# A four-layer graph network: two slots of one node tile summed in one PSUM bank before VectorE adds them

## The chip, the cores and the metric

The kernel runs on 1 core of one Trainium2 chip. The metric is the device time of one execution in microseconds (us), the median over runs. TensorE multiplies matrices into PSUM, VectorE (DVE) and ScalarE (ACT) work elementwise, GpSimd (POOL) here issues the gathers, SyncE (SP) issues plain transfers.

## The reference

A graph of 3125 nodes and 53125 edges, 256 features, goes through four attention layers. Each is, in short:

```python
h     = x @ W                                   # per head
e     = leaky_relu(a_src[src] + a_dst[dst])     # a score per edge and head
p     = exp(e - segment_max(e, dst)[dst])
out   = segment_sum(p * h[src], dst) / segment_sum(p, dst)
```

Layers 0 and 1 have 4 and 8 heads; layer 2 (4 heads) swaps the roles of source and destination; layer 3 runs two such convolutions (4 and 8 heads) and joins them by a last product. Each layer has its own norm, bias and residual.

## The kernel before

**Sorting.** The edges are sorted twice, by destination (`by_dst`, layers 0, 1, 3) and by source (`by_src`, layer 2). The sorted edges lie in *slots* of 128, one edge per partition; every slot belongs to one *node tile* of 128 nodes (25 tiles). `by_dst` has 464 slots, about 18 to a tile. `next_places` (from L371) counts slots per tile and packs the tile numbers of 4 slots into one integer of `tiles4` (L437 to L439); it is a block of its own, and its VectorE operations run one behind the other.

**The stream.** In each layer `stream_edges` walks over the slots in chunks of `CS`: 32 slots with 4 heads (layers 0 and 2), 16 in layers 1 and 3, so 15, 29, 14 and 29 chunks. All loops of it are unrolled, and every engine works through its list in the written order. For a slot:

- GpSimd gathers the 128 source rows from HBM by an indirect DMA (L1173), up to 96 slots ahead (48 in layer 3).
- The softmax weights of a chunk come from the *chain* of the chunk before: VectorE's `score` (L1381 to L1394, which waits for the chunk's gathered rows), `largest` (L1406 to L1409), `carries` (L1416 to L1426) and `shift` (L1432 to L1442), each followed by a small product on TensorE (`turn_scores`, `turn_ends`, `turn_carry`, `turn_back`), then ScalarE's exponential (L1319, L1321). With 16-slot chunks `score` runs at a chunk's start and the others after its groups of four 0, 1 and 2.
- The rows are multiplied by their weights: in layers 0 to 2 VectorE does two of every four slots (L1477) and ScalarE two (L1330); in layer 3 ScalarE does the first convolution's 4 heads of every slot and VectorE the second convolution of four slots at once.
- TensorE sums a slot's rows by node: one product of a one-hot matrix (`rows_onehot`, L1459) with the rows (L1281) for each convolution, in f32, which the trace shows as two or four records per slot. The sum goes to PSUM tile `m_p`, and VectorE adds it to `acc` at the slot's node tile, a number read from `tiles4` at run time (`four_tiles`, L78).

`m_p` has 4 buffers in layers 0 to 2, and `BANKS = 4 // NC`, that is 2, in layer 3, where a buffer is two banks (`NC` = 2 convolutions). All 8 banks of PSUM are taken. In `sums` (L1270) TensorE waits, before slot `s`, for the add of slot `s - BANKS`. `pick_own` (L1222), the product that fetches each edge's own-node score, stands in TensorE's list behind a group of four (in layers 1 and 3 behind groups 1 and 2, 8 slots each), with tile numbers that TensorE reads itself. VectorE's order in a group of four is

```python
add(gg, 0, ids); scale(gg + 1); add(gg, 1, ids)
rows_onehot(gg + 2, 0, 2); add(gg, 2, ids); rows_onehot(gg + 2, 2, 4)
add(gg, 3, ids); chain(c + 1, i)
```

At a chunk's start VectorE also rescales one tile of `acc` (L1451).

## Time and profile before

| | us |
|---|---|
| median of 3 runs (4902.48 to 4909.39) | 4905.24 |
| the profiled execution | 4901.73 |
| its span, first to last instruction | 4899.9 |

The profile is of one execution. `x464` is a count of instructions, a mean is in ns, L1281 is a line of the kernel, "idle before" is the engine's idle time in front of such instructions with what ended it. A number behind a tile's name tells the layer (`acc.1` is layer 0, `acc.4` layer 3); some of layer 3's small tiles lie in `xres.1`. The granted clock of TensorE is 1.00 at 2.4 GHz and 0.50 at 1.2 GHz.

### The profile page before, as it was taken

The page shows a single profiled execution, that of the slowest core. Times are in us where ns is not written, and L with a number is a line of the kernel's source. Part 1 is how long each engine was busy: PE and PEld are TensorE (multiplying, and loading weights), DVE is VectorE, ACT ScalarE, POOL GpSimd, SP SyncE. Part 2 cuts the span into 40 slices and gives each one's busy share as a digit, 9 for nine tenths or more (in the row PEclk, how much of TensorE's full clock was granted, in tenths as well). Part 3 has the DMA queues.
Part 4 walks back from the last instruction along what each step waited for, and adds up shares of the span by engine and source line. Part 5 has one row for each costly group of instructions (what it writes and reads, how often), then busy time and mean ns, then how long its engine had stood idle before and what let it go on. Part 6 is the DMA issues. An engine that isn't in the chain of part 4 may idle for free. (4 is left out here: it accounts for less than half of the span.)

```text
span 4899.9 us, 71994 instructions
## 1 busy us (share of the span) xinstructions
PE 3153.6 (64%) x13174; PEld 2163.4 (44%) x13174; DVE 3423.1 (70%) x11000; ACT 2251.0 (46%) x8908; POOL 2881.1 (59%) x2739
## 2 busy tenths in 40 slices
PE   1688885888534666646777754566654577777776
PEld 0466664666422444424444433344432344444444
DVE  5887775666454666675888883666763688888887
ACT  0355554555332333344666754233325354455545
POOL 0377776777607777715777734777730655555632
PEclk9955556555566777766777766777876788888989
DMA  1000000000024444414555523444431765555631
GB/s 50 1 2 2 2 2 2 2 2 2 3 65 143 133 123 131 126 20 131 146 144 142 147 56 117 121 131 132 131 45 54 224 169 163 163 164 162 169 83 61
DMA packets 235827, 448.84 MB, mean 92 GB/s; under 512 B 80264, under 2 KB 132390, under 8 KB 235110
## 3 DMA queue, kind: packets, MB, share of 16 engines
q0 software_dynamic: 130816, 317.16, 25.2%
q1 hardware_dynamic: 104752, 128.89, 8.1%
q8 instruction: 82, 1.34, 0.1%
q14 instruction: 177, 1.45, 0.1%
HBM read 416.04 MB, written 29.80 MB: 91 GB/s over the span
## 5 line engine op out<-in xcount | busy, mean ns | idle before, releaser
L1173 POOL DMA_INDIRECT rows.4<-feats,by_dst_other.1 x464 | 548.8, 1183 | 563.8 <-issue 343.1
L1173 POOL DMA_INDIRECT rows.1<-feats,by_dst_other.1 x464 | 490.1, 1056 | 280.1 <-POOLq L935 138.9
L1173 POOL DMA_INDIRECT rows.2<-feats,by_dst_other.1 x464 | 482.0, 1039 | 284.7 <-POOLq L935 143.5
L1173 POOL DMA_INDIRECT rows.3<-feats,by_src_other.1 x448 | 476.4, 1063 | 260.8 <-issue 131.1
L617 POOL DMA_INDIRECT by_dst_records<-r_rec.1,r_idx.1 x448 | 443.4, 990 | 156.3 <-issue 127.4
L617 POOL DMA_INDIRECT by_src_records<-r_rec.2,r_idx.2 x416 | 413.8, 995 | 143.6 <-issue 113.7
L1330 ACT ACTIVATE rows.4<-rows.4,xres.1 128x65 f32<-128x65 f32 x1856 | 448.0, 336 | 0.9
L1330 ACT ACTIVATE rows.2<-rows.2,e_prob.2 128x33 f32<-128x33 f32 x1856 | 397.9, 314 | 0.0
L1281 PE MATMUL m_p0.4<-rows.4,xres.1 128*128 128x264 f32 x928 | 311.0, 465 | 109.4 <-DVE acc.4 L1487 105.6
L1281 PE MATMUL m_p1.4<-rows.4,xres.1 128*128 128x264 f32 x928 | 318.2, 475 | 62.7 <-ACT rows.4 L1330 33.8
L1281 PEld LDWEIGHTS m_p1.4<-rows.4,xres.1 128*128 128x128 f32 x928 | 200.2, 230 | 159.1 <-ACT rows.4 L1330 81.1
L1281 PEld LDWEIGHTS m_p0.4<-rows.4,xres.1 128*128 128x128 f32 x928 | 189.8, 223 | 162.8 <-ACT rows.4 L1330 93.9
L561 PEld LDWEIGHTS r_pl.1<-k_table.1,r_loT.1 128*128 128x128 f32 x896 | 213.1, 327 | 40.5 <-issue 29.0
L1330 ACT ACTIVATE rows.1<-rows.1,e_prob.1 128x65 f32<-128x65 f32 x928 | 224.1, 335 | 0.5
L1487 DVE TENSOR_TENSOR acc.4<-acc.4,m_p0.4 128x528 f32 x232 | 163.4, 704 | 80.2 <-PE m_p0.4 L1281 39.5
L1330 ACT ACTIVATE rows.3<-rows.3,e_prob.3 128x65 f32<-128x65 f32 x896 | 216.3, 335 | 0.5
L561 PEld LDWEIGHTS r_pl.2<-k_table.2,r_loT.2 128*128 128x128 f32 x832 | 194.3, 322 | 37.4 <-issue 27.4
L1487 DVE TENSOR_TENSOR acc.4<-acc.4,m_p1.4 128x528 f32 x232 | 162.7, 701 | 53.4 <-PE m_p1.4 L1281 46.7
L1313 ACT ACTIVATE e_factor.4<-e_pc.4 128x12 f32<-128x12 f32 x29 | 5.3, 181 | 410.4 <-DVE xres.1 L1432 410.4
L561 PE MATMUL r_pl.1<-k_table.1,r_loT.1 128*128 128x25 f32 x896 | 190.9, 365 | 0.0
L1313 ACT ACTIVATE e_factor.1<-e_pc.1 128x4 f32<-128x4 f32 x15 | 2.6, 174 | 408.8 <-DVE e_chosen.1 L1432 408.8
L1313 ACT ACTIVATE e_factor.3<-e_pc.3 128x4 f32<-128x4 f32 x14 | 2.4, 174 | 402.4 <-DVE e_chosen.3 L1432 402.4
(764 smaller groups left out, 9190.7 us busy)
## 6 DMA issues: line engine op xcount, KB each, us to landing
e_line.1<-by_dst_own_row SPq DMA_DIRECT2D x29, 512.0 KB, 4.9
e_line.2<-by_dst_own_row SPq DMA_DIRECT2D x29, 512.0 KB, 4.6
e_line.4<-by_dst_own_row SPq DMA_DIRECT2D x58, 256.0 KB, 5.2
e_line.3<-by_src_own_row SPq DMA_DIRECT2D x28, 512.0 KB, 5.0
xres.1<-by_dst_masks SPq DMA_DIRECT2D x232, 48.0 KB
e_mask.2<-by_dst_masks SPq DMA_DIRECT2D x29, 320.0 KB
rows.1<-feats,by_dst_other.1 POOLq DMA_INDIRECT x464, 2.9
rows.2<-feats,by_dst_other.1 POOLq DMA_INDIRECT x464, 4.0
```

The source lines that it names most:

```text
L561: ins = pe.matmul(p_look[:, j, 0:T], ohloT[:, j, :], g.k_table[:, quarter % 2, j, :], start=True, stop=True)
L617: pool.indirect_dma_start(out=g.records, out_offset=bass.IndirectOffsetOnAxis(ap=idx[:, quarter, j:j + 1], axis=0), in_=rec[:, quarter, j, ...
L1173: pool.indirect_dma_start(out=rows[:, s % RING, :], out_offset=None, in_=feats, in_offset=bass.IndirectOffsetOnAxis(ap=g.other[:, s:s + 1] ...
L1281: ins = pe.matmul(pp[s % BANKS][:, k, 0:AW], oh[:, gg % 3, j, :], rows[:, s % RING, row0[k]:row0[k] + AW], start=True, stop=True)
L1313: act.activation(factor[:, :], pcar[:, FACT:FACT + HS], ACT.Exp).then_inc(S["rescale"].sem, 1)
L1330: ins = act.activation(part, part, ACT.Copy, scale=prob[:, c % 2, i, heads0[k] + h:heads0[k] + h + 1])
L1487: dve.tensor_tensor(a, a, pp[s % BANKS][:, :, 0:AW], ALU.add).then_inc(S["added"].sem, 1)
```

## The change

For the graphs by destination (`PAIRS = g.paired`), slots are summed in *groups*. A chunk of `m` slots has `m / 2 + 1` groups: group `k` is opened by slot `2k` (the last one by slot `m - 1`). Every odd slot but a chunk's last joins the group before it or the one behind it, whichever is of its tile; every tile but the last now has at least two slots, so that one of both fits. Which of the two is read at run time from `joined4`, and chooses the PSUM buffer. A product of zeros of one column for each convolution closes a group. VectorE adds once per group. `released` and `summed_by` move the release of the gathered rows and one-hots by a slot, since an odd slot is summed behind the next even one.

```diff
@@ next_places (VectorE's list; for by_dst alone)
+                link(dve.tensor_scalar(nslot[:, 0:T - 1], nslot[:, 0:T - 1], 2.0, None, ALU.max))
...
+                link(dve.scalar_tensor_tensor(tp, four[:, :, 3], float(T), four[:, :, 2], ALU.mult, ALU.add))
+                link(dve.scalar_tensor_tensor(tp, tp, float(T), four[:, :, 0], ALU.mult, ALU.add))
+                link(dve.tensor_scalar(tp, tp, float(T), None, ALU.mult))
+                link(dve.tensor_tensor(tp[:, 1:W4], tp[:, 1:W4], four[:, 0:W4 - 1, 2], ALU.add))
+                link(dve.tensor_copy(g.bases4[:, :], tp[:, :]))
+                link(dve.memset(alike[:, :], 0.0))
+                link(dve.tensor_tensor(alike[:, 4:SLOTS + 3], tf[:, 0:SLOTS - 1], tf[:, 1:SLOTS], ALU.is_equal))
+                link(dve.tensor_scalar(apart[:, :], alike[:, :], -1.0, 1.0, ALU.mult, ALU.add))
...
+                # three more scalar_tensor_tensor of 116 columns make g.joined4
@@ stream_edges
-        pp = [ps(f"m_p{j}", [P, NC, 512], F32, c2) for j in range(BANKS)]
+        pp = ps("m_p", [P, BANKS, NC, 512], F32, c2)
@@ tensor
+            def opening(s, group):
+                scaled(s)
+                if group >= BANKS:
+                    pe.wait_ge(S["added"].sem, S["added"].at(group_added(group - BANKS)))
+                for k in range(NC):
+                    ins = pe.matmul(pp[:, group % BANKS, k, 0:AW], oh[:, s // 4 % 3, s % 4, :],
+                                    rows[:, s % RING, row0[k]:row0[k] + AW], start=True, stop=False)
+                ins.then_inc(S["slot_sums"].sem, 1)
+            def joining(s, group, ahead):
+                scaled(s)
+                to, back = group % BANKS, (group - 1) % BANKS
+                at = pe.snap(ahead[0] + back) if to > back else pe.snap(ahead[1] * back)
+                for k in range(NC):
+                    ins = pe.matmul(pp[:, bass.ds(at, 1), k, 0:AW].rearrange("p a f -> p (a f)"), ..., start=False, stop=False)
+                ins.then_inc(S["slot_sums"].sem, 1)
+            def closing(group):
+                for k in range(NC):
+                    ins = pe.matmul(pp[:, group % BANKS, k, 0:1], zeros[:, :], zeros[:, 0:1], start=False, stop=True)
+                ins.then_inc(S["closed"].sem, 1)
...
-                    sums(gg, 0)
-                    sums(gg, 1)
+                        before, middle = joined_ahead(pe, g, gg, i == 0)
+                        opening(s0 + 4 * i, group)
+                        if i > 0:
+                            joining(s0 + 4 * i - 1, group, before)
+                            closing(group - 1)
...
-                    sums(gg, 2)
-                    sums(gg, 3)
+                        opening(s0 + 4 * i + 2, group + 1)
+                        joining(s0 + 4 * i + 1, group + 1, middle)
+                        closing(group)
+                        if i == m // 4 - 1:
+                            closing(group + 1)
+                            opening(s0 + m - 1, group + 2)
+                            closing(group + 2)
@@ vector
+            def add_group(c, k, tile):
+                group = group0(c) + k
+                dve.wait_ge(S["closed"].sem, S["closed"].at(group + 1))
+                ... # waits for the add before, then adds pp[:, group % BANKS] to acc at tile
...
+                        tiles = base_tiles(dve, g, gg, T, i == 0, last)
+                        if i == 0 and c > 0:
+                            rescale(c, tiles[1])
+                        if i > 0:
+                            add_group(c, 2 * i - 1, tiles[0])
+                        scale(gg + 1)
+                        rows_onehot(gg + 2, 0, 2)
+                        add_group(c, 2 * i, tiles[1])
+                        rows_onehot(gg + 2, 2, 4)
+                        if last:
+                            add_group(c, 2 * i + 1, tiles[2])
+                            add_group(c, 2 * i + 2, tiles[3])
```

`joined_ahead` and `base_tiles` read one integer from SBUF into a register of TensorE or VectorE and take it apart, as `four_tiles` does.

## Rows read from the trace of the kernel before

**Rows 1.** The page's first part: busy time of each engine, share of the span, instructions.

```profile
PE 3153.6 (64%) x13174; PEld 2163.4 (44%) x13174; DVE 3423.1 (70%) x11000; ACT 2251.0 (46%) x8908; POOL 2881.1 (59%) x2739
```

**Rows 2.** Busy time by stretch, layers 0, 1, 3: PE, PEld, DVE, ACT, POOL, clock, DMA.

```profile
1520.00:2129.00 609.00, 381.31 (x1435) 261.49 (x1436) 414.63 (x1113) 226.98 (x938) 450.69 (x426) 0.73 0.45 123
2278.00:2889.00 611.00, 453.25 (x1574) 278.40 (x1575) 508.55 (x1450) 407.14 (x1904) 455.49 (x439) 0.70 0.51 138
3860.00:4767.00 907.00, 669.98 (x2492) 444.26 (x2492) 747.66 (x1532) 458.55 (x1876) 518.96 (x436) 0.86 0.58 160
```

**Rows 3.** Line L1173, the gathers: min/median/max ns, first and last start.

```profile
L1173 POOL DMA_INDIRECT rows.1<-feats,by_dst_other.1 x464: 1018/1022/1513, 1469.0 to 2099.3; - x155
L1173 POOL DMA_INDIRECT rows.2<-feats,by_dst_other.1 x464: 1017/1022/1345, 2243.8 to 2866.0; - x155
```

**Rows 4.** Waits in layer 0 (1520 to 2129 us): total us, times, longest.

```profile
DVE e_scores.1 L1389 <- DMA rows.1<-feats,by_dst_other.1: 117.1, 13, 16.6
```

**Rows 5.** Waits in layer 1 (2278 to 2889 us).

```profile
DVE e_scores.2 L1389 <- DMA rows.2<-feats,by_dst_other.1: 11.5, 3, 6.4
```

**Rows 6.** Waits in layer 3 (3860 to 4767 us).

```profile
ACT e_factor.4 L1313 <- DVE xres.1 L1432: 397.7, 28, 38.2
...
PE m_p0.4 L1281 <- DVE acc.4 L1487: 105.2, 88, 2.4
...
PE m_p1.4 L1281 <- DVE acc.4 L1487: 25.8, 44, 0.7
```

**Rows 7.** Timeline of layer 3, one chunk: start us, duration us, what.

```profile
4302.03 1.84 PE L1281 MATMUL m_p1.4<-rows.4,xres.1 128*128 128x264 f32 x4 [0.65 <-DVE acc.4 L1487]
...
4304.08 0.70 DVE L1487 TENSOR_TENSOR acc.4<-acc.4,m_p1.4 128x528 f32 x1 [0.83 <-PE m_p1.4 L1281]
...
4311.19 0.49 PEld L1235 LDWEIGHTS e_po.4<-e_parts.4,e_hot.4 128*128 128x128 bf16 x4
...
4313.31 1.13 PE L1281 MATMUL m_p0.4<-rows.4,xres.1 128*128 128x264 f32 x4
...
4318.41 0.70 DVE L1487 TENSOR_TENSOR acc.4<-acc.4,m_p0.4 128x528 f32 x1
...
4319.23 0.74 PEld L1281 LDWEIGHTS m_p0.4<-rows.4,xres.1 128*128 128x128 f32 x4 [0.28 <-issue]
...
4320.19 0.75 DVE L1384 TENSOR_REDUCE xres.1<-e_po.4 128x192 f32<-128x576 f32 x1
...
4322.84 0.77 DVE L1451 TENSOR_TENSOR acc.4<-acc.4,e_factor.4 128x260 f32 x2
...
4323.72 0.70 DVE L1487 TENSOR_TENSOR acc.4<-acc.4,m_p0.4 128x528 f32 x1
4324.34 1.25 DVE L1477 TENSOR_TENSOR rows.4<-rows.4,xres.1 128x1056 f32<-128x1056 f32 x1
...
4325.51 0.70 DVE L1487 TENSOR_TENSOR acc.4<-acc.4,m_p1.4 128x528 f32 x1
4326.12 0.42 DVE L1459 TENSOR_TENSOR xres.1<-iota_row.1,by_dst_klo.1 128x256 f32<-128x256 f32 x1
...
4329.28 0.68 DVE L1406 TENSOR_TENSOR_SCAN xres.1<-xres.1,e_pt.4 96x256 f32<-96x256 f32 x1
...
4332.06 0.70 DVE L1487 TENSOR_TENSOR acc.4<-acc.4,m_p0.4 128x528 f32 x1 [0.71 <-issue]
```

**Rows 8.** Busy time by stretch, two slots back to back, at half and full clock.

```profile
4305.20:4309.05 3.85, 3.85 (x10) 2.56 (x9) 2.81 (x9) 0.00 (x0) 2.94 (x4) 0.50 0.53 141
4313.30:4315.30 2.00, 2.00 (x9) 1.42 (x8) 1.48 (x5) 0.34 (x1) 1.39 (x3) 1.00 0.50 135
```

**Rows 9.** Line L80, TensorE's reads of tile numbers: min/median/max ns.

```profile
L80 PEldq TENSOR_LOAD <-by_dst_tiles4.1 x348: 295/301/491, 1480.3 to 4734.8; - x174
```

**Rows 10.** Timeline of the sorting, operations on one partition.

```profile
173.98 0.63 DVE L435 TENSOR_SCALAR h_tf.1<-h_pt.1 1x464 f32<-1x464 f32 x1 [1.86 <-PE h_pt.1 L406]
174.64 0.35 DVE L437 SCALAR_TENSOR_TENSOR h_tp.1<-h_tf.1 1x116 f32<-1x116 f32 x1
```

More of the change, by code:

```diff
@@ L48, in __init__ @@
         self.rows = self.slots // 4
+        self.paired = loops
 def later(t, least):
@@ L81, in four_tiles, with base_tiles, joined_ahead @@
     return [eng.snap(v % T), eng.snap((v // T) % T), eng.snap((v // T ** 2) % T), eng.snap(v // T ** 3)]
+def base_tiles(eng, g, word, T, first, last):
+    v = eng.value_load(g.bases4[0:1, bass.ds(word, 1)], min_val=0, max_val=T ** 4 - 1)
+    before = None if first else eng.snap(v % T)
+    here = eng.snap((v // T) % T)
+    return (before, here, eng.snap((v // T ** 2) % T), eng.snap(v // T ** 3)) if last else (before, here)
+def joined_ahead(eng, g, word, first):
+    v = eng.value_load(g.joined4[0:1, bass.ds(word, 1)], min_val=0, max_val=15)
+    middle = (eng.snap(v % 2), eng.snap((v // 4) % 2))
+    return (None if first else (eng.snap((v // 2) % 2), eng.snap(v // 8)), middle)
 def build(nc, A, out):
@@ L439, in _ @@
             link(dve.scalar_tensor_tensor(g.tiles4[:, :], tp[:, :], float(T), four[:, :, 0], ALU.mult, ALU.add))
+            if g.paired:
+                W4 = SLOTS // 4
+                link(dve.scalar_tensor_tensor(tp[:, :], four[:, :, 3], float(T), four[:, :, 2], ALU.mult, ALU.add))
+                link(dve.scalar_tensor_tensor(tp[:, :], tp[:, :], float(T), four[:, :, 0], ALU.mult, ALU.add))
+                link(dve.tensor_scalar(tp[:, :], tp[:, :], float(T), None, ALU.mult))
+                link(dve.tensor_tensor(tp[:, 1:W4], tp[:, 1:W4], four[:, 0:W4 - 1, 2], ALU.add))
[3 more added lines that the diff above has]
+                link(dve.tensor_scalar(apart[:, :], alike[:, :], -1.0, 1.0, ALU.mult, ALU.add))
+                yes, no = [t[:, 4:SLOTS + 4].rearrange("a (n b) -> a n b", b=4)[:, :, 1] for t in (alike, apart)]
+                yes_before, no_before = [t[:, 0:SLOTS].rearrange("a (n b) -> a n b", b=4)[:, :, 3] for t in (alike, apart)]
+                link(dve.scalar_tensor_tensor(tp[:, :], no_before, 2.0, no, ALU.mult, ALU.add))
+                link(dve.scalar_tensor_tensor(tp[:, :], tp[:, :], 2.0, yes_before, ALU.mult, ALU.add))
+                link(dve.scalar_tensor_tensor(g.joined4[:, :], tp[:, :], 2.0, yes, ALU.mult, ALU.add))
         cnt.base += n[0]
@@ L1101, in added_by, with group0, summed_by, released @@
         return s + 1 + chunk_of(s) * NC
+    def group0(c):
+        return c * (CS // 2 + 1)
+    def summed_by(s):
+        c = chunk_of(s)
+        s0, m = chunks[c]
+        i = s - s0
+        if not PAIRS or i in (0, m - 1):
+            return s + 1
+        return s + 2 if i % 2 else s
+    def released(gg):
+        return max(summed_by(s) for s in range(4 * gg, 4 * gg + 4))
+    def group_added(k):
+        return k + 1 + (k // (CS // 2 + 1)) * NC
     def halves(c):
@@ L1294, in _ @@
                     gg = s0 // 4 + i
-                    sums(gg, 0)
-                    sums(gg, 1)
+                    group = group0(c) + 2 * i
+                    if PAIRS:
+                        before, middle = joined_ahead(pe, g, gg, i == 0)
[3 more added lines that the diff above has]
+                            closing(group - 1)
+                    else:
+                        sums(gg, 0)
+                        sums(gg, 1)
                     if c + 1 < NCH:
@@ L1486, in add @@
                 a = acc[:, bass.ds(ids[j], 1), :].rearrange("p a (k f) -> p (a k) f", k=NC)
-                dve.tensor_tensor(a, a, pp[s % BANKS][:, :, 0:AW], ALU.add).then_inc(S["added"].sem, 1)
+                dve.tensor_tensor(a, a, pp[:, s % BANKS, :, 0:AW], ALU.add).then_inc(S["added"].sem, 1)
+            def add_group(c, k, tile):
+                group = group0(c) + k
+                dve.wait_ge(S["closed"].sem, S["closed"].at(group + 1))
+                if group:
+                    dve.wait_ge(S["added"].sem, S["added"].at(group_added(group - 1) + (NC if k == 0 else 0)))
+                a = acc[:, bass.ds(tile, 1), :].rearrange("p a (k f) -> p (a k) f", k=NC)
+                dve.tensor_tensor(a, a, pp[:, group % BANKS, :, 0:AW], ALU.add).then_inc(S["added"].sem, 1)
             steps_of = (score, largest, carries, shift)
@@ L1516, in _ @@
                     gg = s0 // 4 + i
-                    ids = four_tiles(dve, g, gg, T)
-                    if i == 0 and c > 0:
-                        rescale(c, ids[0])
-                    add(gg, 0, ids)
-                    scale(gg + 1)
-                    add(gg, 1, ids)
-                    rows_onehot(gg + 2, 0, 2)
-                    add(gg, 2, ids)
-                    rows_onehot(gg + 2, 2, 4)
-                    add(gg, 3, ids)
+                    if PAIRS:
+                        last = i == m // 4 - 1
+                        tiles = base_tiles(dve, g, gg, T, i == 0, last)
[10 more added lines that the diff above has]
+                            add_group(c, 2 * i + 2, tiles[3])
+                    else:
+                        ids = four_tiles(dve, g, gg, T)
+                        if i == 0 and c > 0:
+                            rescale(c, ids[0])
+                        add(gg, 0, ids)
+                        scale(gg + 1)
+                        add(gg, 1, ids)
+                        rows_onehot(gg + 2, 0, 2)
+                        add(gg, 2, ids)
+                        rows_onehot(gg + 2, 2, 4)
+                        add(gg, 3, ids)
                     chain(c + 1, i)
```

37 lines of the change are left out of this document (30 added, 7 removed).

## The prediction, made before the changed kernel ran

> **What bounds the kernel now.** The page's first part comes first: no engine is near its whole span, VectorE leads with 70% [rows 1]. That average is over stages with different limits, so the next view is the busy time of the three layers that change, then the waits of each.
>
> Layer 0 is bound by GpSimd's gathers. 464 of them start between 1469.0 and 2099.3, one in 1.361 us [rows 3], and the shortest takes 1.018 us. VectorE is busy 68% of the stretch [rows 2] and at 13 of the chunks' scores it waits for the last gathered rows, 117.1 us together [rows 4]. What VectorE saves here makes that wait longer.
>
> Layer 1 has the same gather pace, 622.2 / 463 = 1.344 us a slot or 21.5 us a chunk [rows 3], while its chunks take 611 / 28 = 21.8 us [rows 2]. VectorE is busy 83% and waits for rows only three times, 11.5 us [rows 5]: it and the gathers are level.
>
> Layer 3 is another case: 907 / 28 = 32.4 us a chunk, VectorE busy 26.7 of them, TensorE 23.9 [rows 2]. ScalarE waits 14.2 us a chunk for VectorE [rows 6], so it is not the limit. VectorE's list is: spacing .62 us for an add (4323.72 to 4324.34), 1.17 for the scaling (to 4325.51), .41 for a one-hot [rows 7]. A group of four costs 4 x .62 + 1.17 + 2 x .41 = 4.47, the score's step 3.53 (4320.19 to 4323.72, with one-hots and rescale), `largest` 2.78 (4329.28 to 4332.06, with the read of the tile numbers) [rows 7], the other two steps about the same. Sum: 4 x 4.47 + 3.53 + 3 x 2.78 = 29.8. The other 2.6 us are waits for TensorE, which itself waits for VectorE's adds, 105.2 + 25.8 us in the layer [rows 6]: two buffers, each slot's product at the heels of the add of two slots before.
>
> **What the change does in layer 3.** It takes out 16 - 9 = 7 adds a chunk, 7 x .62 = 4.3 us of VectorE's list. But look at the order of TensorE's list with two buffers: open g, join, close g - 1, open g + 1. Opening g + 1 needs the buffer of g - 1, which was closed just before it. So TensorE stands still while VectorE adds, and VectorE cannot add the next group before TensorE has summed two slots. Queued behind that waiting opening are the join, the closing, the chain's turn and `pick_own`. Before, slot s waited for the add of s - 2 while the sum of s - 1 lay ready; that overlap is gone.
>
> One turn of this lock at full clock: add .70 (4318.41 to 4319.11), weight load .12 later [rows 7], two slots of products 2.00 [rows 8], two closing products, and .21 from the last product to the add (4302.03 + 1.84 = 4303.87, then 4304.08) [rows 7]. The closings have no row: the nearest are four small products whose weight loads take .49 [rows 7], .12 each; zero if the pipeline hides them, .38 if both cost three times that. I take .2, as they are one column wide. With .03 between load and product: K = 3.26 us. At half clock the two slots take 3.85 [rows 8], the closings .3, K = 5.21.
>
> A chunk, from the last add of one to the last add of the next, at full clock:
> - to the first group's add: .62 + 3.53 + 1.17 + .41 = 5.73 (TensorE's three slots fit beside it)
> - to the second: VectorE's .62 + .41 + 2.78 = 3.81, more than K
> - three turns of K: 9.78
> - two turns in which `pick_own` lies behind the closing: it starts .21 before the add, takes 2.12 (4311.19 to 4313.31) [rows 7], then the new read of the join flags is exposed. The read has no row; a read of tile numbers is .30 [rows 9] and its arithmetic comes on top: .5, bounds 0 and .8. -.21 + 2.12 + .5 + 2.00 + .2 + .21 = 4.82 each, 9.64 (VectorE's steps there end at about 3.9 and hide)
> - the last group has one slot: .70 + .12 + half of 2.00 + .1 + .21 + .15 (load and fill) = 2.3
>
> Sum 31.3 us. At half clock: four turns of 5.21, two of -.21 + 2.12 + .5 + 3.85 + .3 + .21 = 6.77, 3.3 for the last group, and 7.0 for the first (the score's turn and three slots at half speed, bounds 6 and 8): 44.7. The granted clock was 0.86 [rows 2], which is 28% of the time at 0.50. I keep that, since TensorE's work per us hardly changes. 1 / (.72 / 31.3 + .28 / 44.7) = 34.1 us a chunk, against 32.4: +1.7 x 29 = **+50 us**. So the removed adds are worth 4.3, and the exposed products 6.0. Bounds from the same rows: -33 with the clock at 1.00 throughout, +143 with it at 0.73. The release of rows and one-hots one slot later costs nothing in this sum: the one-hots waited for belong to the iteration before and their slots are closed before VectorE comes to them, and the gathers of layer 3 have slack (POOL busy 18.5 of 32.4) [rows 2].
>
> **Layers 0 and 1.** Four buffers there, so opening g needs the add of g - 4, long done: no lock. 217 adds go in layer 0 (464 - 247), 203 in layer 1 (464 - 261). Beside the gathers they are worth nothing. They count behind the last gather, where some 32 slots remain: 14 or 15 adds fewer at about .35 spacing (half of layer 3's width, so a little over half of .62) is 5 us, of which TensorE's closings and reads give some back. I take -3 in layer 0 (bounds -6 and +6), -6 in layer 1, where VectorE also loses its small lag behind the gathers (bounds -10 and the rival below).
>
> **Sorting.** Twelve dependent operations more, once: eight of 116 columns at .39 (.35 and the gap), three of 464 columns at .66 (173.98 to 174.64) [rows 10], one of 25 columns at about .2: 5.3 us. Nothing lies beside them in this block: +5. Each layer's zeroed tile is one small fill at most, 0.
>
> **Sum.** 50 - 3 - 6 + 5 = +46 on the profiled execution's 4901.7, that is 4948; the median of the runs stands 3.5 higher, so **4951 us**.
>
> **A rule that speaks against this.** The Trainium skill, "TensorE: Matmul & The Clock Gate", section "HAM oscillation — how this bites in real kernels", reports of a kernel whose products were made contiguous that PSUM double-buffering on top gave no further gain. In the rows here TensorE waits 131 us for buffers that are double [rows 6], so single use can't be free. By the rule the lock would cost nothing; what it would give is the first rival.
>
> **Rivals.**
> 1. *The adds' saving comes through whole* (it ends on the other side, faster). The mechanism: TensorE's two slots fit beside VectorE's scaling, one-hots and chain steps. It decides where K's TensorE part, 2.6 us, is below what VectorE has between two adds. For it: behind the second half of a group VectorE has 3.2 us. Against: behind the first half it has only 1.6, and `pick_own` takes 2.12 of two of the others. Its time: 4.3 x 29 = -126, with the other terms -130: 4775.
> 2. *The clock rises in layer 3.* Fewer, longer bursts of products keep it at 1.00: 31.3 us, -33, in all 4868. For it: the 0.86 is the highest of the layers, and there the products are densest [rows 2]. Against: an idle us in each turn.
> 3. *The clock falls in layer 3* to layer 0's 0.73 [rows 2]: 54% of the time at half, 37.3 us a chunk, +143, in all 5044. For it: the idle stretch between two groups, the same each time. The same page of the Trainium skill, section "A second HAM failure mode: psum-queue depth-cycling", describes this, a clock that goes up and down because TensorE idles briefly between groups of products as PSUM buffers go round.
> 4. *TensorE becomes the limit in layer 1.* It is busy 16.2 of 21.8 us there [rows 2]. Nine closings (.1) and four exposed reads (.5) add 2.9. It decides if the 5.6 us of idle time are all waits that remain: up to +2.9 x 29 = +84, in all 5041. Against: most of that idle time is TensorE ahead of VectorE.
>
> That the change does not do what it says is no rival: the groups are fixed in the unrolled lists, whatever the data.
>
> **How the numbers follow.** The forecast has .56 and a range of its own of 4915 to 5000 (closings and reads at their bounds, the clock a few hundredths either way). Rival 1 has .09, rival 2 .17, rival 3 .12, rival 4 .06. The range for 8 in 10 reaches from rival 2 to rival 3: 4860 to 5040; rival 1 and the far side of 3 are left out. A difference of 0.2%, 10 us, is about what this kernel's measurement can tell. Slower by more: .50 of the forecast, .12 of rival 3 and .05 of rival 4, .67. Within: .05 of the forecast's near end and .01 each of rivals 2 and 4, .07. Faster: the rest of rivals 1 and 2, .25, and .01 of the forecast, .26.
>
> **What would show it.** In layer 3's timeline each weight load of an opening starts .12 us behind the end of the add just before it, and each add .21 behind a closing product; VectorE's waits there for TensorE go from under 5 us a chunk to about 11, while its busy time falls by 7 x .70 = 4.9. The distance of the scores would be 34.1 us. In layers 0 and 1 the gathers keep 1.36 and 1.34 us a slot, and the wait for rows grows. Between the sorts VectorE has 12 operations and 5 us more. I am wrong if TensorE's products run on during the adds in layer 3, if its granted clock leaves 0.80 to 0.92, or if layer 1's gathers slow down.

## The result, and the profile after

The changed kernel took 4881.76 us (median of 6 runs, 4875.48 to 4885.39), the kernel before 4905.14 beside it (4901.02 to 4909.39, 6 runs): ratio 0.9953, 95% interval 0.9941 to 0.9966. It is faster by a little under half a per cent, where 4951 us, a loss, was forecast. The profiled execution took 4882.44 us, its span 4880.6.

First, where the time went. The gathers of each layer mark its start. Line, engine, count, min/median/max ns, first and last start; the kernel before:

```profile
L1173 POOL DMA_INDIRECT rows.3<-feats,by_src_other.1 x448: 1017/1022/1525, 2991.6 to 3603.3; - x150
L1173 POOL DMA_INDIRECT rows.4<-feats,by_dst_other.1 x464: 1017/1022/2040, 3821.6 to 4714.9; - x155
```

and the kernel after:

```profile
L1237 POOL DMA_INDIRECT rows.1<-feats,by_dst_other.1 x464: 1015/1019/1525, 1474.3 to 2107.5; - x155
L1237 POOL DMA_INDIRECT rows.2<-feats,by_dst_other.1 x464: 1015/1019/1554, 2249.0 to 2884.9; - x155
L1237 POOL DMA_INDIRECT rows.3<-feats,by_src_other.1 x448: 1015/1019/1524, 3007.8 to 3618.9; - x150
L1237 POOL DMA_INDIRECT rows.4<-feats,by_dst_other.1 x464: 1013/1019/2025, 3837.1 to 4694.7; - x155
```

Each stretch runs from one layer's first gather to the next layer's (with [rows 3] for the first two layers before), and for layer 3 to the end of the span, in us:

| stretch | before | after | difference | forecast |
|---|---|---|---|---|
| up to layer 0 (sorting) | 1469.0 | 1474.3 | +5.3 | +5 |
| layer 0 | 774.8 | 774.7 | -0.1 | -3 |
| layer 1 | 747.8 | 758.8 | +11.0 | -6 |
| layer 2 (not changed) | 830.0 | 829.3 | -0.7 | 0 |
| layer 3 and the tail | 1078.3 | 1043.5 | -34.8 | +50 |
| sum | 4899.9 | 4880.6 | -19.3 | +46 |

Busy time of the engines, answering to [rows 1]:

```profile
PE 3105.7 (64%) x14124; PEld 2240.8 (46%) x14204; DVE 3134.5 (64%) x10392; ACT 2250.6 (46%) x8908; POOL 2864.3 (59%) x2739
```

Busy time by stretch in layers 0, 1 and 3, answering to [rows 2], 28 chunks in the third:

```profile
1525.00:2136.00 611.00, 398.25 (x1668) 275.52 (x1669) 339.43 (x905) 226.98 (x938) 453.97 (x426) 0.71 0.44 122
2282.00:2892.00 610.00, 461.80 (x1789) 306.61 (x1789) 424.63 (x1226) 400.12 (x1872) 470.14 (x439) 0.69 0.51 139
3874.60:4743.30 868.70, 604.02 (x2981) 453.78 (x2982) 617.30 (x1336) 458.44 (x1876) 487.15 (x436) 0.90 0.59 167
```

VectorE worked 288.6 us less, and the span fell by 19.3. In layer 3 a chunk fell from 32.4 to 31.0 us (868.7 / 28) while VectorE's part of it fell from 26.7 to 22.0: of 4.7 us saved, 1.4 arrived. The clock went from .86 to .90.

The waits of layer 3 (3870 to 4743 us) show what took the saving:

```profile
ACT e_factor.4 L1429 <- DVE xres.1 L1550: 362.8, 28, 36.9
...
DVE acc.4 L1613 <- PE m_p.4 L1381: 204.7, 164, 3.0
...
PE m_p.4 L1364 <- DVE acc.4 L1613: 143.5, 147, 2.0
```

VectorE's adds (L1613) wait for the closing products (L1381), and TensorE's openings (L1364) wait for the adds. Before, the idle time ahead of VectorE's adds was 80.2 + 53.4 us (groups of instructions in the whole run: busy, mean ns, idle before them, and what ended it):

```profile
L1487 DVE TENSOR_TENSOR acc.4<-acc.4,m_p0.4 128x528 f32 x232 | 163.4, 704 | 80.2 <-PE m_p0.4 L1281 39.5
L1487 DVE TENSOR_TENSOR acc.4<-acc.4,m_p1.4 128x528 f32 x232 | 162.7, 701 | 53.4 <-PE m_p1.4 L1281 46.7
```

After, it was 237.9:

```profile
L1613 DVE TENSOR_TENSOR acc.4<-acc.4,m_p.4 128x528 f32 x261 | 183.5, 703 | 237.9 <-PE m_p.4 L1381 217.8
```

The *lock* is what the prediction called the alternation of TensorE's opening and VectorE's add. One turn of it, and the opening behind it, in the timeline after (start us, duration us, what), answering to [rows 7]:

```profile
4312.37 0.70 DVE L1613 TENSOR_TENSOR acc.4<-acc.4,m_p.4 128x528 f32 x1 [0.48 <-issue]
...
4313.19 0.74 PEld L1364 LDWEIGHTS m_p.4<-rows.4,xres.1 128*128 128x128 f32 x4 [0.60 <-issue]
...
4314.19 1.05 PE L1374 MATMUL m_p.4<-rows.4,xres.1 128*128 128x264 f32 x4
...
4315.54 0.70 DVE L1613 TENSOR_TENSOR acc.4<-acc.4,m_p.4 128x528 f32 x1 [0.77 <-PE m_p.4 L1381]
...
4316.36 0.74 PEld L1364 LDWEIGHTS m_p.4<-rows.4,xres.1 128*128 128x128 f32 x4 [1.13 <-issue]
```

The add starts at 4312.37. The opening's weights follow .12 us behind its end (4313.07 to 4313.19), then the joining, and the next add starts at 4315.54. So the lock is there, and one turn of it takes 3.17 us.

### The profile page after: what moved, and what is told of

Its sections match the earlier page's. It is cut to its first block and busy times, and to the rows that moved or that the text cites. A ratio compares the mean times of both kernels' runs of the same rounds, so it can differ in the third digit from the quotient of the medians.

```text
span 4880.6 us, 74221 instructions
## 1 busy us (share of the span) xinstructions
PE 3105.7 (64%) x14124; PEld 2240.8 (46%) x14204; DVE 3134.5 (64%) x10392; ACT 2250.6 (46%) x8908; POOL 2864.3 (59%) x2739
## 5 line engine op out<-in xcount | busy, mean ns | idle before, releaser
L1237 POOL DMA_INDIRECT rows.4<-feats,by_dst_other.1 x464 | 516.1, 1112 | 560.2 <-issue 341.8
L1237 POOL DMA_INDIRECT rows.2<-feats,by_dst_other.1 x464 | 495.8, 1068 | 281.6 <-POOLq L976 140.5
L1364 PE MATMUL m_p.4<-rows.4,xres.1 128*128 128x264 f32 x1044 | 318.0, 433 | 189.2 <-DVE acc.4 L1613 153.9
L1613 DVE TENSOR_TENSOR acc.4<-acc.4,m_p.4 128x528 f32 x261 | 183.5, 703 | 237.9 <-PE m_p.4 L1381 217.8
L1345 PE MATMUL m_p.3<-rows.3,m_oh.3 128*128 128x260 f32 x896 | 314.7, 505 | 13.7 <-DVE rows.3 L1595 12.9
L1364 PEld LDWEIGHTS m_p.4<-rows.4,xres.1 128*128 128x128 f32 x1044 | 190.3, 203 | 227.8 <-issue 205.2
L1364 PE MATMUL m_p.2<-rows.2,m_oh.2 128*128 128x272 f32 x522 | 260.5, 602 | 29.8 <-issue 18.0
L1374 PE MATMUL m_p.4<-rows.4,xres.1 128*128 128x264 f32 x812 | 254.7, 443 | 0.0
L1364 PE MATMUL m_p.1<-rows.1,m_oh.1 128*128 128x260 f32 x494 | 223.0, 550 | 41.0 <-issue 20.4
L1345 PEld LDWEIGHTS m_p.3<-rows.3,m_oh.3 128*128 128x128 f32 x896 | 210.5, 252 | 75.3 <-DVE rows.3 L1595 30.2
L1605 DVE TENSOR_TENSOR acc.3<-acc.3,m_p.3 128x260 f32 x448 | 189.3, 423 | 63.0 <-PE m_p.3 L1345 30.1
L1613 DVE TENSOR_TENSOR acc.2<-acc.2,m_p.2 128x272 f32 x261 | 113.7, 436 | 144.4 <-PE m_p.2 L1381 105.4
```

Source lines behind the costliest of these rows:

```text
L1237: pool.indirect_dma_start(out=rows[:, s % RING, :], out_offset=None, in_=feats, in_offset=bass.IndirectOffsetOnAxis(ap=g.other[:, s:s + 1] ...
L1345: ins = pe.matmul(pp[:, s % BANKS, k, 0:AW], oh[:, gg % 3, j, :], rows[:, s % RING, row0[k]:row0[k] + AW], start=True, stop=True)
L1364: ins = pe.matmul(pp[:, group % BANKS, k, 0:AW], oh[:, s // 4 % 3, s % 4, :], rows[:, s % RING, row0[k]:row0[k] + AW], start=True, stop=False)
L1374: ins = pe.matmul(pp[:, bass.ds(at, 1), k, 0:AW].rearrange("p a f -> p (a f)"), oh[:, s // 4 % 3, s % 4, :], rows[:, s % RING, row0[k]:row ...
L1605: dve.tensor_tensor(a, a, pp[:, s % BANKS, :, 0:AW], ALU.add).then_inc(S["added"].sem, 1)
L1613: dve.tensor_tensor(a, a, pp[:, group % BANKS, :, 0:AW], ALU.add).then_inc(S["added"].sem, 1)
```

## The experiments

Ratios are to the kernel before, run on the same chip, with 95% intervals. Lines of the diffs are cut.

**Which part does it: pairs in layer 3 alone, in layers 0 and 1 alone.**

```diff
-    PAIRS = g.paired
+    PAIRS = g.paired and NC == 2      # e1; e2: and NC == 1
```

> Slots are paired in layer 3 alone; layers 0 and 1 add every slot as before. Theory (the gain of the change is all layer 3's, 35 us between its first gather and the end, and layer 1 lost 11 us because its gathers became slower): layer 3 again 35 us shorter than before, layer 1's gathers back to 622 us, sorting +5, so 4905 - 35 + 5 = 4875 us. Rival (the 35 us of layer 3 hang on something the earlier layers do, for instance the state in which they leave the clock): layer 3 is less than 20 us shorter and the time is 4885 or more.

> Slots are paired in layers 0 and 1 alone; layer 3 adds every slot as before, with two buffers. Theory (the pairing is a loss in layer 1, where the gathers set the pace): 4905 + 5 for sorting + 11 for layer 1 = 4921 us, layer 3 in 1078 us from its first gather to the end as before. Rival (the pairing gains behind the last gather in both layers, as the prediction had it): 4905 + 5 - 9 = 4901 us.

e1: 4885.8 us, 0.9962 (0.995 to 0.9974). e2: 4914.6 us, 1.0026 (1.0016 to 1.0036). Layer 3, measured as in the table above, took 1056.4 in e1 and 1069.4 in e2; layer 1 took 754.2 and 761.3. (The same layer 3 comes out up to 13 us apart from trace to trace, 1043.5 after and 1056.4 in e1, so the ratios decide.) The gain is layer 3's, and the pairs in layers 0 and 1 cost a little, some 5 us of e2's 11 being the sorting. Neither run met its theory: e1 was to take 4875 and landed on its rival's side by a little (4885 or more), e2 was to take 4921. The two differences, -18 and +11 us, with the sorting in both, add up to less gain than the -23 of the whole change. Whether that is noise or an effect of the earlier layers on layer 3 stays open.

**Layer 1: is it the order of VectorE's instructions?** In pairs VectorE makes the first one-hots right behind the scaling, with no add between them, and layer 1's gathers keep GpSimd busy for 495.8 us where it was 482.0.

```diff
+                        if NC == 1:                       # e3, in the kernel after
+                            rows_onehot(gg + 2, 0, 2)
                         if i > 0:
                             add_group(c, 2 * i - 1, tiles[0])
...
+                    if n == 1:                            # e4, in the kernel before
+                        rows_onehot(gg + 2, 0, 2)
                     add(gg, 1, ids)
```

> The changed kernel, but in layers 0 and 1 VectorE makes the first two one-hots ahead of the add of a group, so that an add (which reads PSUM) stands on either side of the scaling, instead of scaling and one-hots back to back. Theory (a gather that starts while VectorE works on two SBUF operands is held up, and long stretches of such work hold it up longest): layer 1's gathers take 622 to 627 us instead of 636, their mean goes from 1.068 to about 1.045 us, the time is 4871 us. Rival (the gathers are slower because of what pairing does to TensorE or the release of rows): they stay at 636 us and the time at 4882.

> The kernel before, but in layer 1 VectorE makes the first two one-hots right behind the scaling, ahead of the second add; nothing is paired. Theory (the order on VectorE slows the gathers): layer 1's gathers go from 622 to about 632 us, their mean from 1.039 to about 1.06, and the time to 4915 us. Rival (it is the pairing, not the order): 622 us and 4905.

e3: 4885.55, 0.9966 (0.9952 to 0.9979), layer 1 at 759.1: no gain, and the gathers' mean is 1.073 us, not 1.045 as the theory wanted. e4: 4922.77, 1.0036 (1.0022 to 1.005), layer 1 at 777.9. Its gathers did what the theory said, 1.065 us in the mean and 634.1 from first to last, with nothing paired: so the order of VectorE's list can lengthen them. But two adds now stand next to each other and the second waits .32 us for the first, so the time isn't the gathers' alone. The two runs disagree, and the question stays open.

**Layer 3: are the reads of the tile numbers the cost?** `pick_own` reads four words of tile numbers a chunk and works out sixteen addresses. e5 leaves the reads out and takes tile 0 for every slot, so the scores of layer 3 are those of tile 0.

```diff
-                        ids = four_tiles(pe, g, s // 4, T)
+                        ids = [0, 0, 0, 0] if NC == 2 else four_tiles(pe, g, s // 4, T)
```

> The changed kernel, but in layer 3 TensorE's own-score products take tile 0 for every slot instead of a tile number read at run time (the scores come out of the wrong tile; the work is the same but for the reads). The prediction's price for the two stretches behind which an opening waits was 2.12 + .5 us each; the trace after shows only one of them exposed, by .9 us. Theory (the reads are mostly hidden, since TensorE's sequencer runs ahead while products stand in its queue): 25 us less than the changed kernel, 4857. Rival (the prediction's step): up to 60 us less, 4822.

4801.88 us, 0.9792 (0.9775 to 0.9808): 80 us less than the kernel after, in layer 3, and more than either expectation (25, or up to 60). The mean clock there is .98, so TensorE runs almost throughout at the higher of its levels (2.4 GHz); after, it is .90. The same stretch of the kernel after, and below it of e5:

```profile
3880.00:4680.00 800.00, 559.25 (x2768) 420.37 (x2768) 567.67 (x1230) 423.01 (x1732) 471.14 (x423) 0.90 0.62 176
```

```profile
3880.00:4680.00 800.00, 528.56 (x3030) 409.75 (x3029) 622.87 (x1342) 458.98 (x1880) 487.93 (x428) 0.98 0.62 178
```

To read the direct cost apart from the clock's, I took the distances of the nine adds of a chunk (28 chunks), and those at full clock by themselves (us; the mean over all in the second and fourth row):

| from add to add | 0-1 | 1-2 | 2-3 (pick_own) | 3-4 | 4-5 (pick_own) | 5-6 | 6-7 | 7-8 | 8-0 (scores) | sum |
|---|---|---|---|---|---|---|---|---|---|---|
| after, full clock | 3.74 | 3.17 | 3.59 | 3.17 | 4.01 | 3.17 | 1.02 | 1.21 | 5.18 | 28.26 |
| after, all | 3.79 | 3.62 | 4.88 | 3.73 | 4.10 | 3.37 | 1.02 | 1.21 | 5.18 | 30.90 |
| after, mean clock | .94 | .88 | .82 | .84 | .98 | .95 | .99 | 1.00 | 1.00 | .905 |
| e5, all | 3.87 | 3.29 | 3.56 | 3.17 | 3.82 | 3.17 | 1.02 | 1.21 | 5.18 | 28.30 |

e5's own distances at full clock sum to 28.03. That is only .2 us below the first row, but the first row is not a fair sample. Eight products of `pick_own` start either close together, within .2 us, or *spread* over 1.4 to 1.7 us, and the turns that kept the full clock are mostly those with the products close together. In the kernel after (27 chunks with such products):

| distance | products | how many | at full clock, us (cases) | the clock falls within it |
|---|---|---|---|---|
| 2-3 | spread | 20 | 4.21 (1) | 19 |
| 2-3 | close together | 7 | 3.50 (6) | 0 |
| 4-5 | spread | 18 | 4.13 (15) | 3 |
| 4-5 | close together | 9 | 3.82 (9) | 0 |

The 4.21 is one case; e6, e7 and e13 have one each too, of 4.20, 4.20 and 4.16, and e1 has four of 4.16 to 4.29. In e5 all the products are close together. With the spread turns counted as often as they occur, the two distances are 4.0 us each at full clock, and a chunk of the kernel after is 28.7. So, as an estimate, the spreading costs .6 us a chunk directly, and the other 2.0 of the 2.6 us come through the clock: of the 80 us some 18 and 57. Over these 28 chunks the lower clock stood for 164 us in the kernel after, and for 25 in e5.

**The lock: two buffers or four, single slots or pairs.** A slot's sum in layer 3 fills two banks. Cut from 264 to 256 columns each, its two halves fit in one, and four buffers find room. These kernels leave out the last 8 columns of each half.

```diff
-    BANKS = 4 // NC
+    BANKS = 4 if NC == 1 else 4                  # w4; w2: else 2
-        pp = ps("m_p", [P, BANKS, NC, 512], F32, c2)
+        pp = ps("m_p", [P, BANKS, 512], F32, c2)
```

> The changed kernel, but in layer 3 each product sums only the first 256 of its 264 columns, so that both convolutions of a slot fit one PSUM bank (the last 8 columns of each stay zero); still two buffers, slots still paired. It is the base for the two kernels beside it. 8 of 264 columns less on TensorE and VectorE: layer 3 about 15 us shorter than in the changed kernel, 4867 in all.

> As the two-bank kernel of this call, but with four one-bank buffers in layer 3. Theory (the lock of opening against add costs what the prediction says, about 6 us a chunk less what VectorE's own list then takes): a chunk falls to VectorE's list, 26 to 27 us, so layer 3 is 90 to 120 us shorter than with two, 4760 in all. Rival (the lock is harmless; the chunk is bound by the chain and ScalarE): less than 20 us shorter, above 4845.

> 256 of 264 columns and four one-bank buffers in layer 3 as beside, but slots added one by one there (layers 0 and 1 stay paired). With the two others it tells what an add is worth where no buffer is short. Theory: VectorE's list alone sets the pace, 29.8 us and few waits, so a chunk is 4 us longer than with pairs and four buffers, some 110 us, 4870 in all. Rival (adds hide behind TensorE even then): within 30 us of the paired one.

> 256 of 264 columns in layer 3, two one-bank buffers, slots added one by one there (layers 0 and 1 stay paired): the fourth corner beside the two-bank and four-bank kernels. Theory (two buffers cost the single adds less than the pairs, since a slot's sum lies ready while the one before is added): 60 to 80 us more than with four buffers, 4890, where the pairs lost 105. Rival (the shortage costs both alike): 105 more, 4925.

| layer 3, 256 columns | single slots | pairs |
|---|---|---|
| two buffers | 4894.74, 1.0002 (.9992 to 1.0012) | 4868.36, .9926 (.9909 to .9943) |
| four buffers | 4819.88, .983 (.9813 to .9846) | 4763.58, .9716 (.97 to .9732) |

The idle time ahead of the adds with two buffers and pairs,

```profile
L1614 DVE TENSOR_TENSOR acc.4<-acc.4,m_p.4 128x512 f32 x261 | 179.2, 687 | 234.7 <-PE m_p.4 L1382 206.5 <-issue 27.4 <-DVE acc.4 L1614 0.8
```

and with four:

```profile
L1614 DVE TENSOR_TENSOR acc.4<-acc.4,m_p.4 128x512 f32 x261 | 179.1, 686 | 122.0 <-PE m_p.4 L1382 78.4 <-issue 33.9 <-DVE acc.4 L1614 8.0
```

The shortage of buffers costs the pairs .9926 - .9716 = 2.1%, 103 us, and the single slots 1.7%, 84 us. The lock is real and dear, but it took the place of a shortage nearly as dear; the pairs keep 1.1% with four buffers and .8% with two. The single slots with four buffers were expected 110 us behind the pairs, or within 30: it was 56.

**Reading ahead.** If a stall between the reads counts, both words of a turn read first should help: in the kernel after (e6), with pairs in layer 3 alone (e7), in the kernel before (e8).

```diff
+                    if s % 8 == 0:
+                        ids = four_tiles(pe, g, s // 4, T)
+                        ids += four_tiles(pe, g, s // 4 + 1, T)
                     if i == 0:
                         pe.wait_ge(S["own_hot"].sem, S["own_hot"].at(hh + 1))
```

> The changed kernel, but TensorE reads the tile numbers of all eight slots of an own-score batch ahead of its products, in all layers, instead of four, four products, the next four. Every read and every product of before is there. Theory (the time was not in the reads but in the idle gap between two short batches, behind which the granted clock falls): layer 3's clock goes from 0.90 to about 0.98 and its chunk from 31.0 to about 28.5 us, 4882 - 75 = 4807 us. Rival (without reads it was faster because 16 register computations a chunk were gone): the clock stays at 0.90 and at most 15 us are gained, 4867.

> As the kernel beside it, but slots are paired in layer 3 alone. Theory: layer 1's 5 to 9 us come back on top, 4800 us, the fastest of all that compute everything. Rival (TensorE's reads in one batch already free layer 1): the same time as the kernel beside it.

> The kernel before with the eight tile numbers read ahead of the batch, no pairs. It tells what pairing is worth in layer 3 once the clock is up. By the distances of the adds in the trace of before, a chunk is 30.2 us at full clock against 32.4, so at most 64 us are to be had. Theory: the gap lowers the clock here too, 4903 - 50 = 4853 us, and pairing is then worth about 45. Rival (before, the clock falls for the waits between single slots, not for this gap): less than 15 us, above 4888.

e6: 4878.31, 0.996 (.9946 to .9973). e7: 4877.22, 0.9964 (.9951 to .9976). e8: 4899.63, 1.0006 (.9996 to 1.0015). No gain over the same kernel without the edit anywhere. The timeline of e6 shows why: the products after the reads are still spread, eight over 1.58 us, where a later eight take .37 (start us, duration us):

```profile
4306.66 1.58 PE L1300 MATMUL e_po.4<-e_parts.4,e_hot.4 128*128 x8
4330.61 0.37 PE L1300 MATMUL e_po.4<-e_parts.4,e_hot.4 128*128 x8
```

**Reads, computed addresses, or register steps?** e11 keeps the reads and gives the products tile 0; e12 reads one word once and takes addresses from those registers; e13 reads word 0 every time, so that all is as in the kernel after but the tiles are those of e12. In all three layer 3's scores are not those of each slot's own tile.

```diff
-   parts[:, :, bass.ds(ids[s % 4], 1), :]
+   parts[:, :, bass.ds(0 if NC == 2 else ids[s % 4], 1), :]         # e11
...
+   if c == 0 and s == s0: once.append(four_tiles(pe, g, 0, T))      # e12
+   ids = once[0]
...
-   ids = four_tiles(pe, g, s // 4, T)
+   ids = four_tiles(pe, g, 0 if NC == 2 else s // 4, T)             # e13
```

> The changed kernel, layer 3 only: pick_own still reads its four words of tile numbers a chunk and works out the sixteen numbers, but its products take tile 0 by a fixed address (own scores of layer 3 are therefore those of tile 0). The kernel without reads and without computed addresses took 0.9792 of the time before, the changed kernel 0.995. Theory A, the reads themselves (four TENSOR_LOADs a chunk of 0.3 us with their register work) stretch TensorE's gaps and bring the lower clock: 0.993 to 0.997, clock in layer 3 0.90. Theory B, the address computed before each of the sixteen short products spaces them out and brings the lower clock: 0.979 to 0.983, clock 0.98. Both in part: between.

> The changed kernel, layer 3 only: pick_own reads one word of four tile numbers once, ahead of the first chunk, and every product takes its address from those registers (own scores of layer 3 are therefore those of the first four slots' tiles). Theory A (the reads): no reads are left, 0.979 to 0.983, clock in layer 3 0.98. Theory B (the computed addresses): 0.993 to 0.997, clock 0.90. If both give about half, the clock answers to the sum of TensorE's gaps, whatever they come from.

> The changed kernel, layer 3 only: pick_own reads as often as it does and works out the address before each of the sixteen products anew, but always reads word 0 of the tile numbers, so that its products take the same tiles as in the runs without reads and with addresses from registers (own scores of layer 3 are therefore those of the first four slots' tiles). Theory, the register step of 0.12 us ahead of each product (416 of them in 810 us of the changed kernel, none in the three runs that gained) stretches eight products from 0.35 to 1.5 us and brings the lower clock: no gain over the changed kernel, 0.993 to 0.998 of the time before, clock in layer 3 0.90. Rival, the tile that the products read (always tile 0 in the three runs that gained) and not the register steps: 0.979 to 0.983, clock 0.98.

e11: 4801.34, 0.9802 (.9785 to .9818). e12: 4802.52, 0.9805 (.9789 to .9821). Each gives the whole gain, so neither the reads nor an address in a register is the cause. e13: 4877.65, 0.9943 (.9923 to .9962), no gain: nor is it the tile read. What is left is a register step of TensorE's sequencer ahead of each product, which e5, e11 and e12 lack (e11 drops it as the numbers aren't used, e12 works it out once). The slow kernels have the steps together with the reads, though; no run here has the steps without the reads, so the steps are shown to be needed for the loss, not to be enough for it. `pick_own`'s line in the kernel after (min/median/max ns, first and last start):

```profile
L1299 PEldq FUSED_REGOPS  x416: 91/118/140, 3895.2 to 4681.4; - x139
L1299 PEld LDWEIGHTS e_po.4<-e_parts.4,e_hot.4 x416: 95/96/111, 3895.9 to 4681.6; 128*128 128x128 bf16 x139
```

In e11 the first of the two rows is missing, while its reads are there:

```profile
L81 PEldq TENSOR_LOAD <-by_dst_tiles4.1 x108: 294/300/310, 3889.4 to 4633.1; - x108
...
L1299 PEld LDWEIGHTS e_po.4<-e_parts.4,e_hot.4 x432: 94/96/99, 3890.7 to 4634.1; 128*128 128x128 bf16 x144
```

The timeline after shows the spreading: four products at pace, a gap with the read in it, and four over .82 us:

```profile
4338.41 0.25 PE L1299 MATMUL e_po.4<-e_parts.4,e_hot.4 128*128 x4
...
4339.17 0.82 PE L1299 MATMUL e_po.4<-e_parts.4,e_hot.4 128*128 x4 [0.51 <-issue]
```

In e11, eight in .35 us:

```profile
4313.95 0.35 PE L1299 MATMUL e_po.4<-e_parts.4,e_hot.4 128*128 128x36 bf16 x8
```

Layer 3's clock in e13 is .92, in e11 and e12 .98. Three turns 2-3 of e13, the first two with the products spread and the third with them close together (busy time by stretch, then the clock):

```profile
3892.03:3896.20 4.17, 3.03 (x18) 2.32 (x18) 2.67 (x12) 0.00 (x0) 3.26 (x4) 1.00 0.77 208
3920.90:3926.75 5.85, 4.71 (x18) 3.36 (x18) 2.65 (x11) 0.00 (x0) 4.63 (x5) 0.71 0.71 189
4141.75:4145.25 3.50, 2.56 (x14) 2.09 (x14) 2.66 (x11) 0.00 (x0) 0.74 (x1) 1.00 0.61 159
```

The clock falls in 23 of e13's 24 spread turns 2-3 and in none of the three others.

**Splitting them.** e14 puts the sixteen products in four turns of four.

```diff
+                    if NC == 2 and c + 2 < NCH and i in (2, 3):
+                        pick_own(c + 2, 4, 8 * (i - 2) + 4)
...
-                        pick_own(c + 2, 8, 8 * (i - 1))
+                        pick_own(c + 2, 4 if NC == 2 else 8, 8 * (i - 1))
```

> The changed kernel, layer 3 only: pick_own's sixteen products come in four turns of four in place of two of eight, one behind each of four groups. In the changed kernel's trace four products behind their read run at full pace (0.25 us) and the next four are spread over 0.8 us, as TensorE's queue has run dry of them. Theory of the register steps: each turn of four runs at full pace, the clock in layer 3 rises from 0.90 to 0.95 to 0.98, ratio to the time before 0.978 to 0.988. Rival, what counts is the number of register steps and reads in a chunk, wherever they are: 0.993 to 0.998, clock 0.90. If a turn of four delays the group behind it as much as one of eight: slower than the changed kernel, 0.998 to 1.005.

4873.5, 0.9939 (.9922 to .9955): the full gain didn't come. Half of the turns still stand spread:

```profile
4323.83 0.28 PE L1299 MATMUL e_po.4<-e_parts.4,e_hot.4 128*128 x4
4328.03 0.85 PE L1299 MATMUL e_po.4<-e_parts.4,e_hot.4 128*128 x4 [0.25 <-issue]
4330.74 0.25 PE L1299 MATMUL e_po.4<-e_parts.4,e_hot.4 128*128 x4
4335.83 0.80 PE L1299 MATMUL e_po.4<-e_parts.4,e_hot.4 128*128 x4 [0.46 <-issue]
```

The lower clock moved with them: distance 2-3 is at full clock in 27 of 28 chunks (after: 8), but 5-6 now has a mean clock of .74 and 5.15 us in place of 3.37. The sum, 30.7 us a chunk, is the same.

**Layer 1's gathers: VectorE's SBUF operands?** In layer 1 the gathers that start during VectorE work on SBUF operands alone are the long ones: 200 of them with a mean of 1.057 us before, 209 with 1.128 after, while all others have 1.025 (264) and 1.020 (255). Two extra instructions a group in layer 0 of the kernel before, with both operands in SBUF (e9) or one in PSUM (e10), were to test that directly.

```diff
+                if n == 0 and j in (1, 2):
+                    dve.tensor_tensor(junk[:, 0:2, :].rearrange(...), xres_row, K["xres"][:, 1, :], ALU.is_equal)
+                    # e10: pp[s % BANKS][:, 0, 0:2 * P] as the second operand
```

> The kernel before with two added VectorE instructions of 128x256 per group of four slots in layer 0 (232 in all, results unused), both operands in SBUF, put beside the adds. Theory, gathers of GpSimd are lengthened only while VectorE works on SBUF operands alone: layer 0's gathers (mean 1.056 us before) rise by 0.04 to 0.12 us, and layer 0, which waits for them, grows by 20 to 60 us, 1.004 to 1.012. Rival, only VectorE's own busy time counts: the gathers stay at 1.056 and layer 0 grows only by what VectorE lacks in reserve, as much here as with one operand in PSUM.

> The same two added instructions per group in layer 0, but with one of the two operands in PSUM. Theory: the gathers stay at 1.056 us within 0.01, and layer 0 grows by less than 10 us, 0.999 to 1.003. Rival (VectorE's busy time): the same growth as its twin with both operands in SBUF, gathers alike in both.

e9: 4910.59, 1.0021 (1.0005 to 1.0037). e10: 4901.91, 1.0014 (1.0004 to 1.0025). Layer 0's gathers, by the busy time of their group:

```profile
L1175 POOL DMA_INDIRECT rows.1<-feats,by_dst_other.1 x464 | 491.7, 1060 | 280.0 <-POOLq L935 139.0 <-issue 131.0 <-PE m_p0.1 L1283 4.6
```

in e9, and in e10:

```profile
L1175 POOL DMA_INDIRECT rows.1<-feats,by_dst_other.1 x463 | 484.5, 1046 | 141.1 <-issue 132.6 <-PE m_p2.1 L1283 3.0 <-PE m_p0.1 L1283 2.7
```

Mean 1.060 and 1.046 us, against 1.056 before: with both operands in SBUF the gathers rose by .004 where .04 to .12 was expected, and the intervals of the two ratios overlap. Layer 0 took 782.6 and 777.9 us (774.8 before). So the theory fails by its own numbers here; it doesn't explain e4's gathers either way. What the pair does show is the reserve of layer 0: VectorE's busy time rose by 61 and 64 us in a stretch of 600, its wait for the last rows fell from 117.1 [rows 4] to 68.4 and 64.0, and the layer grew by 8 and 3 us.

## Why the prediction was wrong

**The order of the sum held up, one term didn't.** The prediction put a chunk of layer 3 at 31.3 us at full clock and 34.1 mixed. Measured: about 28.7 (the estimate above) and 30.9. The step that failed is "two turns in which `pick_own` lies behind the closing", 4.82 us each, 9.64 together; they took about 8.0 together at full clock. Two things were wrong in it.

First, it took the products to stand spread in every turn. The 2.12 us from the first of them to the opening [rows 7] was a fair price for that: in the trace of before 47 of 54 such eights are spread over 1.1 to 2.1 us, with 1.9 in the mean from the first product to the next slot's. In the kernel after they are spread in 38 of 54. In the others TensorE's opening comes early, and VectorE's own list between the two adds decides: 3.50 us in one turn, 3.82 (.62 + .41 + 2.78) in the other. The prediction said that this list ends at about 3.9 and hides; in nearly a third of the turns it doesn't hide.

Second, where they are spread the turn takes 4.21 and 4.13, not 4.82. Of the .61 us in the first, .20 is that the products start .41 us ahead of the add, not .21; .28 is that from the first of them to the opening, with the read of the join flags, it is 2.34 us and not 2.12 + .5; .13 is the stretch from the opening to the add.

**The other terms of the chunk.** The lock's turn: 3.26 forecast, 3.17 measured, three of them. To the first add 5.73, measured 5.18. To the second 3.81, measured 3.74. The last group 2.3, measured 1.02 + 1.21 = 2.23 (the sum has eight steps for nine adds; this one covers two distances). With the two turns: -1.6 - .3 - .55 - .15 = -2.6 a chunk, from 31.3 to 28.7. Times 29 chunks that is 75 us, most of the 85 from the +50 forecast to the -34.8 measured.

**The clock.** Forecast unchanged at .86, measured .90. The surcharge of the lower level was 2.8 us a chunk in the forecast and about 2.2 measured (30.9 - 28.7), .6 a chunk or 17 us less. The rival "the clock rises" had the right sign and a time (4868) nearer the result than the forecast, but on top of a wrong sum. The rival "the clock falls", by the idle stretch in each turn, is ruled out by e5: the same turns of 3.17 us with the same idle stretch ran in a layer with a clock of .98. So the pattern that the Trainium skill describes ("TensorE: Matmul & The Clock Gate", "A second HAM failure mode: psum-queue depth-cycling") isn't enough to lower the clock here. In the kernel after, too, none of the 29 falls of the clock in these 28 chunks lies in a plain turn of the lock: 22 lie in turns with spread products of `pick_own`, 7 in the first turn of a chunk. Why a spread turn 2-3 brings the clock down nearly always and a spread turn 4-5 seldom (19 of 20, 3 of 18) stays open.

**Does single use of a buffer cost something?** The prediction said that it can't be free, against the remark of the Trainium skill (same page, "HAM oscillation — how this bites in real kernels") that PSUM double-buffering gave no further gain. That remark is of another kernel and doesn't carry over to this one: two more buffers took 103 us off the paired kernel and 84 off the single one. This also shows what the prediction left out: the kernel before was already short of buffers, so the lock's 103 us were not new.

**Rival 1, the saving comes through whole** (4775): no with two buffers. With four, pairs against singles gave 56 us of the 126.

**Layer 0.** Forecast -3, measured -0.1 in this pair of traces. The saved work went into idle time, but not where the prediction put it: the wait for the last rows didn't grow (111.4 us against 117.1 [rows 4], in stretches of 611 and 609 us). VectorE's adds wait for the closing products instead, 110.1 us there, where they waited 27.6 for TensorE before.

**Layer 1.** Forecast -6, measured +11.0. Part is the spread from run to run: of kernels with single slots in layer 1, six traces (e4 aside) have 747.8 to 754.2, middle 750.1; of those with pairs, thirteen have 751.6 to 761.3, middle 757.5. So the pairs cost about 7 us there, in their gathers (1.068 us in the mean for 1.039). "Layer 1's gathers slow down" stood in the prediction as a way to be wrong; why they do stays open. Order (e3, e4) and SBUF operands (e9, e10) were tried: e4 shows that order alone can lengthen the gathers as much, but undoing it in e3 didn't shorten them, and e9 and e10 don't account for it. It isn't rival 4, TensorE as the limit: that was to cost 84 us.

**Sorting.** +5 forecast, +5.3 measured, twelve operations more.

## What to carry to other kernels

A stretch on the critical path has a second limit behind it: price both, and count in the trace how often each decides. Here a turn of `pick_own` was priced at 4.82 us throughout, and took 4.2 where its products were spread and VectorE's 3.5 to 3.8 in the others, nearly a third. The same care holds for reading a result: turns picked for their full clock were mostly the unspread ones, and so the direct cost of the others was nearly missed. When a change makes a wait, price first what the same resource cost before it: here a lock of 103 us replaced a shortage of 84. Where short products take their addresses from registers, give each address once, outside the loop if the data allow it; the steps, beside their reads, cost this kernel 80 us, most of it through TensorE's clock, over three times what the change under study gained.

## What the runs showed of the hardware

A register step of .118 us ahead of each of sixteen short products a chunk, beside four reads, cost by estimate .6 us directly and 2.0 us by the granted clock, .90 for .98. Neither the reads (.30 us each, e11) nor addresses held in registers (e12) did so by themselves. The clock fell in 19 of 20 turns 2-3 in which the products were spread, and in none of the 7 in which they weren't. Splitting the products (e14) moved the lower clock from one turn of the chunk to another and left its share. TensorE idling some .9 us in every turn of 3.17 us did not by itself lower the clock (e5). In what arrangement the steps would run ahead of the products, in a kernel that still reads every slot's tile, wasn't found.
